# Attention weights turned by row halves into two PSUM banks, state sums in groups of four, and a new order of work

**Profile.** How to read it: one execution, slowest core, us unless ns; L and a number is a source line. 1 busy time by engine, 2 the same in 40 slices (tenths; PEclk the granted TensorE clock), 3 DMA queues, 4 the chain that set the end, 5 groups by cost and what they waited for, 6 DMA issues and landing times. The chain is left out here.

```text
span 331.2 us, 6349 instructions
## 1 busy us (share of the span) xinstructions
PE 301.7 (91%) x2382; PEld 226.7 (68%) x2382; DVE 259.3 (78%) x539; ACT 163.5 (49%) x344; POOL 105.9 (32%) x112
## 2 busy tenths in 40 slices
...
GB/s 200 242 288 212 204 22 2 0 35 0 2 34 191 1 2 34 0 1 92 133 2 0 2 1 2 33 33 190 2 0 32 3 0 2 1 0 0 3 32 32
DMA packets 9262, 17.08 MB, mean 52 GB/s; under 512 B 2192, under 2 KB 5520, under 8 KB 8720
## 3 DMA queue, kind: packets, MB, share of 16 engines
...
## 5 line engine op out<-in xcount | busy, mean ns | idle before, releaser
L663 PE MATMUL bank<-hT,W 128*128 128x256 f32 x224 | 52.1, 383 | 2.6 <-ACT hT L1000 2.5
L663 PEld LDWEIGHTS bank<-hT,W 128*128 128x128 f32 x224 | 41.9, 191 | 11.6 <-ACT hT L1000 5.9
L1450 DVE TENSOR_TENSOR_SCAN wkv<-dec,wkv 128x512 f32<-128x512 f32 x32 | 38.5, 1218 | 0.0
L663 PE MATMUL bank<-xm,W 128*128 128x256 f32 (+1 forms) x160 | 36.8, 399 | 0.3 <-POOL xm L1651 0.3
L1634 POOL TENSOR_TENSOR probs<-probs,mask1b 128x512 f32<-128x512 f32 x16 | 22.8, 1446 | 39.1 <-DVE probs L1296 39.1
L663 PEld LDWEIGHTS bank<-xm,W 128*128 128x128 f32 (+1 forms) x160 | 25.9, 181 | 12.1 <-issue 6.5
L1296 DVE TENSOR_TENSOR probs<-bank,mask 128x512 f32<-128x512 f32 x32 | 20.6, 680 | 13.9 <-issue 7.7
L663 PE MATMUL bank<-W,hidden 128*128 128x256 f32 x128 | 29.7, 381 | 0.0
L1608 POOL TENSOR_TENSOR rstd<-var_eps,minus_half 128x2 f32<-128x2 f32 x8 | 5.6, 698 | 73.5 <-DVE var_eps L1270 73.5
L663 PEld LDWEIGHTS bank<-W,hidden 128*128 128x128 f32 x128 | 23.8, 190 | 4.9 <-ACT hidden L1088 1.1
L1301 DVE TENSOR_REDUCE row_max<-probs 128x8 f32<-128x512 f32 x32 | 21.5, 676 | 6.6 <-POOL probs L1634 6.6
(11 more groups left out here) (146 smaller groups left out, 583.9 us busy)
## 6 DMA issues: line engine op xcount, KB each, us to landing
...
```

What stands on the lines that cost most here:

```text
L663: return nc.tensor.matmul(o, lhsT, rhs, start=start, stop=stop, **kw)
L1450: v.tensor_tensor_scan(line, lines(dec, n), line, 0.0, ALU.mult, ALU.add).then_inc(s_scanned, 1)
```

**Starting point.**

| what | before |
|---|---|
| median of 3 runs (lowest to highest) | 333.1 us (331.71 to 333.33) |
| the profiled execution's own time | 333.29 us |
| its span | 331.2 us |
| mean granted TensorE clock | 0.985 |
| TensorE matmul busy | 301.7 us (91%) |
| VectorE busy | 259.3 us (78%) |
| ScalarE busy | 163.5 us (49%) |
| GpSimd busy | 105.9 us (32%) |

**Reference program.**

```python
def attention(q, k, v, mask):                       # layer 0, twice: 16 heads of 16
    scores = jnp.einsum('bhqd,bhkd->bhqk', q, k) / jnp.sqrt(jnp.float32(HD))
    scores = scores * mask - 10000.0 * (1.0 - mask)
    probs = jax.nn.softmax(scores, axis=-1)
    return jnp.einsum('bhqk,bhkd->bhqd', probs, v)
...
def step(s, rkvw):                                  # layer 1: 32 heads, 8 x 8 state each
    r_t, k_t, v_t, w_t = rkvw
    a = k_t[..., :, None] * v_t[..., None, :]
    out = jnp.einsum('bhi,bhij->bhj', r_t, u * a + s)
    s = a + w_t[..., :, None] * s
    return (s, out)
```

**Modification.**

- `probs_turn` makes eight transposes of 64 rows by 128 columns in place of four of 128 by 128. Upper rows (partitions 0 to 63) and lower rows (64 to 127) take turns, and go to two banks, which are named separately (`probs_rows0i`, `probs_rows1i`). `s_pt_mm` rises twice for each block.
- `probs_out` copies each block with two instructions of 128x256, one from each bank, into interleaved columns, in place of one of 128x512.
- `J_AT` becomes `[0, 2, 1, 3, 4, 6, 5, 7]`, so that four `j` in a row write four different groups of 32 partitions. In groups 0 to 2 `wkv_sum` runs two steps of four `j`; in group 3 it keeps four steps of two.
- The lists of all engines are written anew (order of steps and banks).

```diff
+IN_FOURS = GROUPS - 1
...
-J_AT = [0, 2, 4, 6, 1, 3, 5, 7]
+J_AT = [0, 2, 1, 3, 4, 6, 5, 7]
...
             def probs_turn(i, n):
+
                 until(s_exped[n % 2], 8 * (n // 2) + i + 1)
-                ps = claim(f"probsT{i}", n)
+                both = [claim(f"probs_rows{up}{i}", n) for up in range(2)]
                 for c in range(4):
-                    last = nc.tensor.transpose(ps[:, c * P:(c + 1) * P],
-                                               probs[:, n % 2, i % RG, 2 * c:2 * c + 2, :].rearrange("p c k -> p (c k)"), ident)
-                last.then_inc(s_pt_mm[n % 2], 1)
+                    src = probs[:, n % 2, i % RG, 2 * c:2 * c + 2, :].rearrange("p c k -> p (c k)")
+                    at = slice(c * SEQ, (c + 1) * SEQ)
+                    for up, ps in enumerate(both):
+                        rows = slice(up * SEQ, (up + 1) * SEQ)
+                        last = nc.tensor.transpose(ps[:, at], src[rows], ident[rows, rows])
+                        if c == 3:
+                            last.then_inc(s_pt_mm[n % 2], 1)
...
             def wkv_sum(q, n):
 
-                until(s_prod, S2 * n + SET * (q + 1))
+                many = RJ if n < IN_FOURS else SET
+                until(s_prod, S2 * n + many * (q + 1))
                 if q == 0:
                     claim("wkv", n)
                 ps = banks[BANKS["wkv", n][0]]
-                for k in range(SET):
-                    j = SET * q + k
+                for k in range(many):
+                    j = many * q + k
                     at = slice(32 * (J_AT[j] % RJ), 32 * (J_AT[j] % RJ) + 32)
...
             def probs_out(i, n):
 
-                act.wait_ge(s_pt_mm[n % 2], 8 * (n // 2) + i + 1)
-                A(probs[:, n % 2, i % RG].rearrange("p c k -> p (c k)"), bank(f"probsT{i}", n), ACT.Copy).then_inc(s_pt_ev[n % 2], 1)
+                act.wait_ge(s_pt_mm[n % 2], 2 * (8 * (n // 2) + i + 1))
+                rows = probs[:, n % 2, i % RG].rearrange("p c k -> p (c k)").rearrange("p (c b q) -> p c b q", b=2, q=SEQ)
+                for up in range(2):
+                    last = A(rows[:, :, up, :], bank(f"probs_rows{up}{i}", n)[:, 0:T].rearrange("p (c q) -> p c q", q=SEQ), ACT.Copy)
+                last.then_inc(s_pt_ev[n % 2], 1)
```

The lists, cut to the steps of one attention of group 0 and the state sums of group 1 on TensorE (after the colon: banks):

```diff
-    ... probs_turn.0.0:2 probs_turn.1.0:3 weigh.0.0:25 weigh.1.0 probs_turn.2.0:3 probs_turn.3.0:4 weigh.2.0 weigh.3.0 ...
+    ... probs_turn.0.0:21 probs_turn.1.0:35 weigh.0.0:12 weigh.1.0 probs_turn.2.0:35 probs_turn.3.0:40 weigh.2.0 weigh.3.0 ...
-    ... wkv_sum.0.1:2 wkv_sum.1.1 mlp_up.0.2:7 mlp_up.1.2:3 mlp_up.2.2:4 mlp_down.0.2:3 mlp_up.3.2:4 wkv_sum.2.1 wkv_sum.3.1 ...
+    ... wkv_sum.0.1:2 mlp_up.0.2:1 mlp_up.1.2:4 mlp_up.2.2:6 mlp_up.3.2:4 mlp_down.0.2:6 probs_turn.0.3:13 wkv_sum.1.1 ...
```

More of the change, by code:

```diff
@@ L91 @@
[L91 to L115, removed]
@@ L116 @@
-    spread.1.3:13 spread.2.3:45 kvr.2.3:0 spread.3.3:36 ffn_gate.0.2:1 wkv_sum.0.3:5 gate_in.0.3:4 wkv_sum.1.3 warm.8.0:6
-    bonus.0.3:3 wkv_sum.2.3 wkv_sum.3.3 warm.9.0:3 heads_turn.0.3:3 warm.10.0:4 ffn_value.0.2:5 wkv_fold.0.3:46 y_turn.0.3:0
-    wkv_out.0.3 warm.11.0:5 norm_turn.4.3:5 warm.12.0:6 ffn_key_last.0.3:65 ffn_gate.0.3:4 ffn_value.0.3:56""",
+    scores.0.0:1345 scores_rest.0.0 key.0.1:2 value.0.0:3 query.0.1:4 probs_turn.0.0:21 probs_turn.1.0:35 weigh.0.0:12
+    weigh.1.0 probs_turn.2.0:35 probs_turn.3.0:40 weigh.2.0 weigh.3.0 scores.0.1:0435 scores_rest.0.1 attended_turn.0.0:2
@@ new lines @@
+    key.1.0:1 attention_out.0.0:2 value.1.0:0 value.0.1:2 norm_turn.1.0:5 probs_turn.0.1:34 query.1.0:1 scores.1.0:2567
+    scores_rest.1.0 probs_turn.1.1:34 key.1.1:1 probs_turn.2.1:05 probs_turn.3.1:62 weigh.0.1:34 weigh.1.1 weigh.2.1
+    weigh.3.1 probs_turn.4.0:26 attended_turn.0.1:3 weigh.4.0:26 probs_turn.5.0:40 attention_out.0.1:5 probs_turn.6.0:04
+    probs_turn.7.0:37 weigh.5.0 weigh.6.0 weigh.7.0 attended_turn.1.0:2 norm_turn.1.1:6 attention_out.1.0:3 query.1.1:6
+    value.1.1:1 scores.1.1:6327 norm_turn.2.0:0 scores_rest.1.1 mlp_up.0.0:4 mlp_up.1.0:3 mlp_up.2.0:2 mlp_up.3.0:3
@@ new lines @@
+    mlp_down.0.0:2 mlp_down.1.0 mlp_down.2.0 mlp_down.3.0 probs_turn.4.1:13 probs_turn.5.1:74 probs_turn.6.1:60
+    probs_turn.7.1:52 weigh.4.1:13 weigh.5.1 norm_turn.0.2:0 weigh.6.1 norm_turn.3.0:2 weigh.7.1 query.0.2:0 lora_in.0.0:2
+    attended_turn.1.1:3 mix.0.0:1564 attention_out.1.1:0 kvr.0.0:5 decay_in.0.0:0 kvr.1.0:5 decay_out.0.0:40 spread.0.0:56
+    norm_turn.2.1:4 key.0.2:0 value.0.2:6 kvr.2.0:5 mlp_up.0.1:4 mlp_up.1.1:5 bonus.0.0:0 mlp_up.2.1:4 scores.0.2:6132
+    mlp_down.0.1:5 mlp_up.3.1:4 wkv_sum.0.0:7 mlp_down.1.1 scores_rest.0.2 wkv_sum.1.0 gate_in.0.0:6 heads_turn.0.0:3
@@ new lines @@
+    mlp_down.2.1 value.1.2:4 mlp_down.3.1 probs_turn.0.2:27 key.1.2:0 y_turn.0.0:1 probs_turn.1.2:32 probs_turn.2.2:67
+    weigh.0.2:51 wkv_out.0.0:2 probs_turn.3.2:67 weigh.1.2 weigh.2.2 weigh.3.2 norm_turn.3.1:6 attended_turn.0.2:5
+    norm_turn.4.0:1 attention_out.0.2:6 lora_in.0.1:1 mix.0.1:6572 ffn_key.0.0:1 norm_turn.1.2:5 kvr.0.1:6 query.1.2:5
+    decay_in.0.1:2 scores.1.2:7035 scores_rest.1.2 decay_out.0.1:16 spread.0.1:72 kvr.1.1:3 ffn_gate.0.0:5 norm_turn.0.3:6
+    probs_turn.4.2:34 ffn_value.0.0:7 kvr.2.1:6 probs_turn.5.2:12 probs_turn.6.2:50 weigh.4.2:34 weigh.5.2 probs_turn.7.2:12
@@ new lines @@
+    weigh.6.2 weigh.7.2 key.0.3:6 attended_turn.1.2:4 query.0.3:3 attention_out.1.2:4 bonus.0.1:6 scores.0.3:3120
+    scores_rest.0.3 value.0.3:4 gate_in.0.1:5 norm_turn.2.2:6 wkv_sum.0.1:2 mlp_up.0.2:1 mlp_up.1.2:4 mlp_up.2.2:6
+    mlp_up.3.2:4 mlp_down.0.2:6 probs_turn.0.3:13 wkv_sum.1.1 mlp_down.1.2 heads_turn.0.1:0 mlp_down.2.2 mlp_down.3.2
+    probs_turn.1.3:45 probs_turn.2.3:21 probs_turn.3.3:36 weigh.0.3:45 weigh.1.3 weigh.2.3 weigh.3.3 y_turn.0.1:3 key.1.3:0
+    norm_turn.3.2:3 attended_turn.0.3:5 wkv_out.0.1:4 attention_out.0.3:5 lora_in.0.2:4 mix.0.2:5376 value.1.3:4
@@ new lines @@
+    norm_turn.1.3:3 norm_turn.4.1:5 query.1.3:7 kvr.0.2:5 scores.1.3:7630 scores_rest.1.3 kvr.1.2:5 spread.0.2:67
+    decay_in.0.2:0 kvr.2.2:5 decay_out.0.2:70 probs_turn.4.3:56 probs_turn.5.3:34 ffn_key.0.1:1 weigh.4.3:75
+    probs_turn.6.3:62 probs_turn.7.3:34 weigh.5.3 weigh.6.3 weigh.7.3 bonus.0.2:0 attended_turn.1.3:7 attention_out.1.3:5
+    ffn_value.0.1:7 ffn_gate.0.1:5 gate_in.0.2:1 norm_turn.2.3:0 wkv_sum.0.2:3 mlp_up.0.3:4 mlp_up.1.3:0 mlp_up.2.3:2
+    wkv_sum.1.2 mlp_down.0.3:0 heads_turn.0.2:2 mlp_up.3.3:1 mlp_down.1.3 mlp_down.2.3 y_turn.0.2:2 mlp_down.3.3
@@ new lines @@
+    wkv_out.0.2:2 warm.5.0:0 warm.6.0:7 norm_turn.3.3:7 warm.7.0:0 norm_turn.4.2:0 lora_in.0.3:7 mix.0.3:0213 ffn_key.0.2:7
+    kvr.0.3:0 decay_in.0.3:1 kvr.1.3:0 spread.0.3:13 spread.1.3:25 decay_out.0.3:04 spread.2.3:16 kvr.2.3:2 spread.3.3:10
+    ffn_gate.0.2:2 wkv_sum.0.3:1 gate_in.0.3:6 wkv_sum.1.3 bonus.0.3:0 warm.8.0:7 wkv_sum.2.3 wkv_sum.3.3 warm.9.0:0
+    heads_turn.0.3:0 warm.10.0:6 ffn_value.0.2:1 wkv_fold.0.3:62 y_turn.0.3:7 wkv_out.0.3 warm.11.0:1 norm_turn.4.3:1
+    warm.12.0:2 ffn_key_last.0.3:21 ffn_gate.0.3:6 ffn_value.0.3:12""",
@@ L126 @@
[L126 to L130, removed]
@@ L141 @@
-    kvr_out.0.3 kvr_out.1.3 state_in.3.3 ffn_square.0.2 decay_exp.0.3 ffn_tanh.0.2 kvr_out.2.3 gate_tanh.0.3 square.0.3
-    fold.0.3 normed.4.3 ffn_relu.0.3 ffn_relu.1.3 ffn_tanh.0.3""",
+    probs_exp.0.1 init_exp.0.0 key_out.1.0 norm.1.0 normed.1.0 value_out.0.1 query_out.1.0 probs_out.0.1 probs_exp.1.1
+    probs_exp.2.1 value_out.1.0 probs_exp.3.1 probs_out.1.1 probs_out.2.1 probs_out.3.1 probs_exp.4.0 probs_out.4.0
+    probs_exp.5.0 attended.0.1 probs_out.5.0 probs_exp.6.0 probs_exp.7.0 probs_out.6.0 probs_out.7.0 norm.1.1 attended.1.0
@@ new lines @@
+    normed.1.1 key_out.1.1 query_out.1.1 norm.2.0 normed.2.0 gelu.0.0 gelu.1.0 gelu.2.0 gelu.3.0 probs_exp.4.1 probs_exp.5.1
+    probs_exp.6.1 norm.0.2 probs_exp.7.1 value_out.1.1 probs_out.4.1 probs_out.5.1 probs_out.6.1 probs_out.7.1 normed.0.2
+    normed.3.0 lora_out.0.0 state_in.0.0 query_out.0.2 attended.1.1 kvr_out.0.0 decay_tanh.0.0 norm.2.1 kvr_out.1.0
+    decay_exp.0.0 key_out.0.2 state_in.1.0 normed.2.1 kvr_out.2.0 gelu.0.1 state_in.2.0 value_out.0.2 gelu.1.1 gelu.2.1
+    state_in.3.0 square.0.0 gelu.3.1 probs_exp.0.2 probs_exp.1.2 gate_tanh.0.0 probs_exp.2.2 probs_out.0.2 y_out.0.0
@@ new lines @@
+    probs_out.1.2 state_in.0.1 probs_out.2.2 probs_exp.3.2 probs_out.3.2 normed.3.1 attended.0.2 normed.4.0 lora_out.0.1
+    key_out.1.2 norm.1.2 normed.1.2 norm.0.3 query_out.1.2 kvr_out.0.1 ffn_square.0.0 decay_tanh.0.1 value_out.1.2
+    kvr_out.1.1 probs_exp.4.2 state_in.1.1 ffn_tanh.0.0 normed.0.3 decay_exp.0.1 probs_exp.5.2 probs_exp.6.2 probs_out.4.2
+    probs_out.5.2 probs_exp.7.2 probs_out.6.2 state_in.2.1 probs_out.7.2 kvr_out.2.1 attended.1.2 key_out.0.3 query_out.0.3
+    norm.2.2 normed.2.2 value_out.0.3 gelu.0.2 state_in.3.1 gelu.1.2 gelu.2.2 probs_exp.0.3 probs_out.0.3 state_in.0.2
@@ new lines @@
```

(71 more changed lines are left out.)

62 lines of the change are left out of this document (removed).

**Outcome.** The edit cost 0.97% of the run time.

The changed kernel did not get faster.

| kernel | median (executions) | ratio to the kernel before, 95% interval |
|---|---|---|
| before | 332.4 us (4) | 1 |
| changed, first measurement | 335.2 us (4) | 1.0097 [1.0061, 1.0132] |
| before, second measurement | 332.0 us (23) | 1 |
| changed, second measurement | 333.2 us (12) | 1.0032 [0.9999, 1.0065] |

What follows compares the result with a forecast made beforehand. TensorE, busy 301.7 of 331.2 us, was taken to bound the kernel. Sums (5.7 us) and transposes (4 us) would save some 10 us, about half kept: 333.1 - 5 = 328 us, range 321.5 to 334.

Steps and rivals of the forecast that it cites:

- Some 10 us of TensorE work: On TensorE, state sums in fours and halved transposes together were to take away some 10 us of work.
- 5.7 us less for summing: State sums of groups 0 to 2: 48 records of 239 ns, run in fours, should need half, 5.7 us less.
- 4 us less for turning: Transposes on TensorE: 256 overlapping halves at about 50 ns, 13 to 14 us in place of 17.8, 4 us less.
- About half of the 10 us is kept: Whole kernel: last group's chain unchanged and TensorE already waiting in the last 31 us, so 333.1 - 5 = 328 us.
- the 5.4 that I took from isolated copies: ScalarE: two copies of about 384 ns replace one of 598, 32 x 170 ns = 5.4 us more.
- The strongest other side: Transposes gain nothing; copies, tighter banks and later sums hold TensorE up, about 336 us; slower by over 0.5% had 0.14.

**Why the prediction was wrong.**

**What was measured, and its main cause.** I predicted 328 us (321.5 to 334), faster with 0.7. The changed kernel took 335.2 us against 332.4 before in the first four executions (ratio 1.0097), and 333.2 against 332.0 in twelve more (1.0032 [0.9999, 1.0065]). The main cause is that the new lists (order of the steps and banks), which I did not price at all, cost 0.7%, 2.2 us, against the 1.5 us that sums in fours give, while halved turns give nothing that can be measured. One step at a time: sums in fours alone, in the old lists, took 0.9954 [0.9927, 0.998] of the kernel before; with the new lists added, 1.002 [0.9992, 1.0047]; with halved turns added as well, 1.0032. The new lists alone, with whole transposes and sums in pairs, took 338.1 us, 1.017 [1.0132, 1.0208]. In two traces at the same clock the change takes 4.7 us of work from TensorE in the first 290 us (273.0 less 0.9 for a filler matmul in the first trace, against 267.4), leaves VectorE's 230 us as they were, and ends 0.3 us later.

**"Some 10 us of TensorE work": near in the rows, twice too large for the engine.** I counted 5.7 us less for summing and 4 us less for turning. The rows lost 4.5 us (15.3 to 10.8) and 4.7 us (17.8 to 13.1). But rows overlap at their edges (all rows of the kernel before add up to 324.4 us, its total is 301.7), and at the same clock TensorE's total fell by only 4.7 us. Half transposes in different rows do overlap: the lower half starts 3 ns behind the upper one. Each takes 51 ns by the row, and my estimate was 50, in part by luck: I took it from the pace of weight loads, while in the trace a pair follows the last one mostly after 58 ns, and the slower first pair of a block and the end of its last one make up the rest. The Trainium skill says the same of the overlap in "TensorE: Matmul & The Clock Gate", section "Part 3: Packing small matmuls — row/col tiling": matmuls whose operands lie in different row groups run at the same time. The trace agrees.

**"About half of the 10 us is kept": the step that failed.** I took TensorE's busy share, 91% of the span and 100% from 160 to 200 us, for proof that its work is the path, and halved it by feel. What was kept is 1.5 us for the sums and nothing that can be measured for the turns. In that stretch VectorE was at 37.9 of 40 us, which I named and did not use.

- Sums in fours alone, with the old lists, took 330.6 us, 0.9954 [0.9927, 0.998]: 1.5 us of the 4.1 that left the row, or some 2.2 us between executions at the same clock of 0.99. A sum can't end before the last product of VectorE, which it adds up; only what comes behind that product is shortened, in the changed kernel from 3.0 to 2.4 us and from 3.5 to 2.2 us in groups 1 and 2.
- Halved turns are worth nothing measurable: the changed kernel with whole turns had 1.002 [0.9992, 1.0047], with halved turns 1.0032, and between two traces at the same clock they bring 0.9 us. The row lost 5.0 us between those two, TensorE's total 2.2. ScalarE pays 2.5 us for the doubled copies, half of the 5.4 that I took from isolated copies of 384 ns, since back to back they add 314 ns each. From its first transpose to the end of its copies a block takes 1.76 us on average, where it took 1.73 with whole turns, so the weighing is not released sooner.

**The new order: left out.** The sum had no term for it, since no row of the kernel before has a price for it. It cost about 0.7%, 2.2 us (0.3% to 1.0%), worked out as 1.002 over 0.9954, both with whole transposes and sums in fours, in the new and the old lists. Whether the order of the steps or their banks cost it stays open; with sums in pairs the same lists lose 1.7%, so the price hangs on what they carry. Two places show in the traces at equal clock. In the first, between 30 and 48 us, the lists of VectorE and GpSimd take the second block of group 1 later, its exponential comes 3.7 us later (3.3 us with the new lists alone), and TensorE is busy for 1.4 us less between 40 and 60 us. In the second, the last four sums of group 0 come behind MLP and score work, and the sum is taken 3.0 us after the last product, where it was 2.4.

**The strongest other side: right in direction, not in its reasons.** I gave 336 us for transposes that gain nothing and for copies, banks and later sums that hold up TensorE. The time went that way, but sums in fours gained, and taking out the halved turns with their second copies and banks gained nothing (1.002 against 1.0032). Banks can hold up TensorE: halved turns in the old lists, with second banks that I chose, took 342.4 us, 1.0304 [1.0242, 1.0367], with 5.6 us of waits for copies ahead of turns.

**The clock: unforeseen, and its trigger is open.** In the traces the granted clock drops to half (1.2 of 2.4 GHz) in stretches of 3.4 or 6.8 us. In the first profiled execution of the changed kernel this happens at 27 us, where TensorE turns and weighs the first blocks, and in the kernel before it does not. Two stretches (busy time of TensorE, weight loads, VectorE, ScalarE and GpSimd, then clock and traffic), before and then after:

```profile
22.00:26.00 4.00, 2.48 (x42) 1.89 (x41) 3.12 (x5) 3.94 (x9) 1.32 (x1) 1.00 0.86 324
27.00:30.40 3.40, 3.36 (x102) 3.12 (x103) 1.90 (x6) 0.69 (x2) 0.00 (x0) 1.00 0.51 152
```

```profile
22.00:26.00 4.00, 2.15 (x52) 1.72 (x50) 3.08 (x5) 3.94 (x11) 1.28 (x1) 1.00 0.82 292
27.00:30.40 3.40, 3.38 (x88) 3.31 (x92) 1.12 (x4) 0.52 (x2) 0.00 (x0) 0.53 0.54 145
```

The faster transposes leave TensorE with 2.15 instead of 2.48 us of work in the four microseconds before. The weighing and the scores behind them then take 1.84 and 2.14 us instead of 1.17 and 1.42, and what follows is 1.4 us late. That looked like the whole cause. But in a later trace of the same kernel the clock stayed full at 27 us, behind 2.17 us of work in the same stretch:

```profile
22.00:26.00 4.00, 2.17 (x54) 1.74 (x50) 3.13 (x5) 3.94 (x11) 1.33 (x1) 1.00 0.64 192
27.00:30.40 3.40, 3.34 (x102) 3.10 (x103) 1.82 (x5) 0.68 (x4) 0.00 (x0) 1.00 0.55 167
```

And a filler matmul of 0.85 us ahead of it gave the changed kernel 1.0031, no better than its 1.0032 without. What stands is a count: 8 of 16 executions of the changed kernel had a mean clock of 0.98 or less, none of 63 of the kernel before, whose lowest was 0.985. Two at a clock of 0.979 took 334.3 us, 2.7 us more than the middle of those at 0.99 (331.6). All four of the first measurement were of this kind, none above 0.979, which goes with most of the difference between 1.0097 and 1.0032. The clock is not all of it: two executions of the changed kernel at 0.985 took 335.3 and 335.4 us, for which no trace shows the reason. With whole turns in the new lists 3 of 10 had 0.98 or less, and with sums in fours alone in the old lists 3 of 11 had 0.979 to 0.982, so neither the halved turns nor the new lists are alone in it. What makes the clock fall in one execution and not in the next is not settled.
